# A graph network on one core: all eight experts of 32 tiles run on PE beside the relation gathers

## The chip, the cores and the metric

One core of a Trainium2 chip runs the whole network in one launch. The metric is device time in microseconds, lower is better. The kernel before was run three times.

## The reference

Four layers act on x, 6250 nodes by 256 values, each adding its output to x: graph attention over 100,000 edges, a feed-forward layer with one expert per node, a relational layer, and a last feed-forward layer. The change concerns the last two:

```python
# relations: 16 relations, one weight per edge
transformed = jnp.einsum('ni,rio->rno', h, weight)          # h = layernorm(x)
msg = transformed[rel_type, src] * norm
out = jax.ops.segment_sum(msg, dst, num_segments=h.shape[0])
# last layer: two of eight experts, chosen once for all nodes by the mean over the nodes
logits = jnp.mean(x, axis=1) @ Wr + br                      # x = layernorm(x)
...
h = gelu(einsum('nd,edf->enf', xf, W1) + b1)                # 8 experts, 256 -> 512
y = einsum('enf,efd->end', h, W2) + b2                      # 512 -> 256
out = einsum('ne,end->nd', w_dense, y)                      # two weights differ from 0
out = layer_norm(out + x, gamma, beta)                      # then x + out
```

The mean over the nodes has one row, so the same two experts with the same two weights serve every node. Which two is known only when the relational layer has summed all nodes.

## The kernel before

The nodes, sorted into an order of degrees, make 49 tiles of 128 (NT); D is 256, KD is 2. The stages are functions that run one after another, each ending in a barrier of all engines: search_and_project and attention (both unchanged), relations, choose_two and feed_forward. Attention leaves x in DRAM (x_moved) and a table `transformed` in DRAM, the 16 transforms of each node. `p.rec` holds the 49 tiles of x in SBUF from relations on.

relations goes through the tiles in order, with three buffers of 32 columns (BUFFERS, in_rounds). Column j of a tile holds, for each of its 128 nodes, the row of `transformed` of the node's j-th edge. POOL issues one indirect DMA of 128 rows of 1 KB for each column that the tile needs (L1335), once the tile's indices (`idx_ready`) are there and its buffer is free (`used`). When a tile's columns have landed (`gathered`, against a count loaded from `until_i`), ACT copies the indices of the tile three further on (L1377), and DVE multiplies each column with its weight and adds it to PSUM bank 0 (L1409, L1410). Ahead of that DVE loads the tile's count of items (L1298) and its landing count (L1304), and copies its weights to `now` (L1415). After the last column it adds the sum to the tile of `p.rec` (L1459), frees the buffer (L1460), takes the moments (L1461, L1462) and copies them to `p.ms` (L1463). A Chain makes each step of DVE that needs the one before wait for it. PE has nothing to do in relations.

choose_two takes the roots of all variances (L1519), runs 49 x 2 matmuls of one column each on PE to sum the normed tiles (L1504; each leaves two records), and from the mean computes the two experts `two_i` and their weights `two_w`.

feed_forward loads the two experts, scales w2 by the two weights (L1739), and goes through 12 groups of four tiles and one of one: DVE norms (L1751), PE transposes (L1646), ACT copies (L1688), PE multiplies by W1 (`into`, L1652), ACT takes the gelu (L1694), PE multiplies by W2 over both experts (`outof`, L1661), DVE takes the output from PSUM and adds the normed x and b2 (L1772, L1775), norms again (L1776 to L1795), adds x (L1798), and POOL scatters the tile to `out` (L1718).

Of the kernel before, what the change touches and what calls it, by code (L numbers as in the profile page):

```python
# [16 lines left out]
F32 = mybir.dt.float32  # L17
# [42 lines left out]
E1, H1 = 8, 512  # L60
CAPACITY = float(-(-N_NODES * 5 // (4 * E1)))
# [38 lines left out]
class Program:  # L100
    def __init__(self, nc, ctx, a):
# [24 lines left out]
        self.ms = self.keep("ms", [P, NT, 4], F32)  # L126
        self.passed = self.sem("passed")
# [4 lines left out]
        self.x_moved = nc.dram_tensor("x_moved", (NP, D), F32, kind="Internal").ap()  # L132
        self.transformed = nc.dram_tensor("transformed", (NP * RELS, D), F32, kind="Internal").ap()
# [1126 lines left out]

def relations(p: Program):
# [3 lines left out]
    BUFFERS = 3  # L1265
    ROUNDS = NT // BUFFERS
    assert ROUNDS * BUFFERS + 1 == NT
    with p.phase() as ctx:
        def sb(n, s, d):
            return ctx.enter_context(nc.sbuf_tensor(n, s, d))  # L1270

        key_i = sb("rel_key_i", [P, NT + BUFFERS, WIN], I32)
        weight = sb("rel_weight", [P, NT, WIN], F32)
        idx = [sb(f"rel_idx{b}", [P, WIN], I32) for b in range(BUFFERS)]
        rows = [sb(f"rel_rows{b}", [P, WIN, D], F32) for b in range(BUFFERS)]
        now = sb("rel_now", [P, WIN], F32)
        until = sb("rel_until", [1, 3, NT], F32)
        until_i = sb("rel_until_i", [1, NT], I32)
# [5 lines left out]
        stats, moments = sb("rel_stats6", [P, 6], F32), sb("rel_moments", [P, 2], F32)  # L1284
        steps_m = p.sem("rel_steps_m")
        tables, step, x_in = p.sem("rel_tables"), p.sem("rel_step"), p.sem("rel_x_in")
        t_key, t_typ = (sb(n, [P, JCOL], I32) for n in ("rt_key", "rt_typ"))
        t_src = sb("rt_src", [P, JCOL], I32)
        t_h = sb("rt_h", [P, JCOL, HT], F32)
        t_named, t_ranks = p.sem("rel_t_named"), p.sem("rel_t_ranks")  # L1290
        idx_ready, gathered, used = ([p.sem(f"rel_{x}{b}") for b in range(BUFFERS)] for x in ("idx_ready", "gathered", "used"))
        added = p.sem("rel_added")
        t_at, t_window, t_idx, t_rows, t_done, t_steps, t_begin = (
            p.sem(f"rel_t_{x}") for x in ("at", "window", "idx", "rows", "done", "steps", "begin"))
        block = ctx.enter_context(nc.Block())
# [7 lines left out]
        def landed(eng, t):  # L1303
            return eng.value_load(until_i[0:1, bass.ds(t, 1)], min_val=16, max_val=16 * WIN * (ROUNDS + 1))  # L1304

        def in_rounds(eng, tile):
            with eng.Fori(0, ROUNDS) as i:
                for b in range(BUFFERS):
                    tile(i, b, BUFFERS * i + b)
            tile(ROUNDS, 0, BUFFERS * ROUNDS)  # L1310

# [5 lines left out]

        @block.sync
        def _(sp):
            sp.dma_start(p.rec[:], p.x_moved.rearrange("(t q) d -> q t d", q=P)).then_inc(x_in, 16)  # L1320

        @block.gpsimd
        def _(pool):
            pool.memset(rows[0][:, COLS1[0]:, :], 0.0).then_inc(used[0], 1)
            pool.wait_ge(tables, 1)

            def tile(i, b, t):
                n, n1 = items(pool, t), items1(pool, t)
                pool.wait_ge(idx_ready[b], i + 1)
                pool.wait_ge(used[b], i + 1)  # L1330
                p.alone(pool)

                def gather(s):
                    for j in range(AT1[s], AT1[s] + COLS1[s]):
                        pool.indirect_dma_start(out=rows[b][:, j, :], out_offset=None, in_=p.transformed[:],  # L1335
                                                in_offset=bass.IndirectOffsetOnAxis(ap=idx[b][:, j:j + 1], axis=0))\
                            .then_inc(gathered[b], 16)

                in_order(pool, n1, gather, slots=SLOTS1)
                with pool.If(n > SLOTS):  # L1340
                    c0 = tail_base(pool, t)
                    with pool.Fori(SLOTS, n) as k:
# [13 lines left out]
                        for j in range(JCOL):  # L1356
                            pool.indirect_dma_start(out=rows[b][:, j, :], out_offset=None, in_=p.transformed[:],
                                                    in_offset=bass.IndirectOffsetOnAxis(ap=t_idx_i[:, j:j + 1], axis=0))\
                                .then_inc(t_rows, 16)
# [3 lines left out]
            in_rounds(pool, tile)  # L1363

        @block.scalar
        def _(act):
            act.activation(rows[1][:, COLS1[0]:, :].rearrange("q j (m c) -> q (j m) c", c=P),
                           spread(p.ones[:], 1, [P, (WIN - COLS1[0]) * KD, P]), ACT.Copy, scale=0.0).then_inc(used[1], 1)
            act.wait_ge(tables, 1)
            for b in range(BUFFERS):  # L1370
                act.activation(idx[b][:], key_i[:, b, :], ACT.Copy).then_inc(idx_ready[b], 1)

            def tile(i, b, t):
                until = landed(act, t)
                act.wait_ge(gathered[b], until)
                p.alone(act)
                act.activation(idx[b][:], key_i[:, bass.ds(t + BUFFERS, 1), :].rearrange("q o j -> q (o j)"),  # L1377
                               ACT.Copy).then_inc(idx_ready[b], 1)

            in_rounds(act, tile)  # L1380

        @block.vector
        def _(dve):
            chain = Chain(p, dve, step)
            chain(dve.tensor_copy(key_i[:, 0:NT, :], p.win[:, 0:NT, 0:WIN]))
            chain(dve.memset(key_i[:, NT:, :], 0))
            chain(dve.tensor_copy(until[:, 0, :], p.items1[:]))
            chain(dve.tensor_scalar(until[:, 0, :], until[:, 0, :], float(SLOTS1), 16.0 * COLS1[1], ALU.min, ALU.mult))
            chain(dve.tensor_scalar(until[:, 0, :], until[:, 0, :], 16.0 * (COLS1[0] - COLS1[1]), None, ALU.add))
            chain(dve.memset(until[:, 1, :], 0.0))  # L1390
            for b in range(BUFFERS):
                chain(dve.tensor_tensor_scan(until[:, 2, b::BUFFERS], until[:, 0, b::BUFFERS], until[:, 1, b::BUFFERS], 0.0,
                                             ALU.add, ALU.add))
            chain(dve.tensor_copy(until_i[:], until[:, 2, :]))
            chain(dve.tensor_tensor(weight[:], spread(p.count[:, 0:WIN], 1, [P, NT, WIN]),
                                    spread(p.info[:, DEG, :], 2, [P, NT, WIN]), ALU.is_lt))
            dve.tensor_tensor(weight[:], weight[:], p.win[:, 0:NT, WIN:2 * WIN], ALU.mult).then_inc(tables, 1)
            dve.wait_ge(tables, 1)
            dve.memset(rows[2][:, COLS1[0]:, :], 0.0).then_inc(used[2], 1)
            chain_k, chain_m, chain_b = (Chain(p, dve, x) for x in (t_steps, steps_m, t_begin))  # L1400
            TAIL_STEPS = 9

            total = p.bank[0][:, 0:D]

            dve.wait_ge(x_in, 16)
# [6 lines left out]
            def tile(i, b, t):  # L1412
                n = items(dve, t)
                until = landed(dve, t)
                chain_m(dve.tensor_copy(now[:], weight[:, bass.ds(t, 1), :].rearrange("q o j -> q (o j)")))  # L1415
                dve.wait_ge(gathered[b], until)
                p.alone(dve)

                def item(s):
                    for j in range(COLS[s]):  # L1420
                        at = AT[s] + j
                        add(rows[b][:, at, :], now[:, at:at + 1], at == 0).then_inc(added, 1)
                        dve.wait_ge(added, at + 1)
# [5 lines left out]
                with dve.If(n > SLOTS):  # L1429
# [4 lines left out]
                    with dve.Fori(SLOTS, n) as k:  # L1434
# [13 lines left out]
                        for j in range(JCOL):  # L1448
                            ins = add(rows[b][:, j, :], t_w[:, j:j + 1])
                            if j < JCOL - 1:  # L1450
                                chain_k(ins)
# [7 lines left out]
                chain_m(dve.tensor_tensor(tile_row(p, t), total, tile_row(p, t), ALU.add))  # L1459
                dve.sem_inc(used[b], 1)  # L1460
                chain_m(dve.bn_stats(stats[:], tile_row(p, t)))  # L1461
                chain_m(dve.bn_aggr(moments[:], stats[:]))  # L1462
                chain_m(dve.tensor_copy(p.ms[:, bass.ds(t, 1), 0:2].rearrange("q o c -> q (o c)"), moments[:]))  # L1463
                chain_m.back(5)

            in_rounds(dve, tile)


def choose_two(p: Program):
# [4 lines left out]
    with p.phase() as ctx:  # L1474
        def sb(n, s, d):
            return ctx.enter_context(nc.sbuf_tensor(n, s, d))

        weight = sb("weight2", [P, NT], F32)
        scaled = sb("scaled2", [P, NT], F32)
# [6 lines left out]
        rooted, weight_ready, means_ready, w_in, summed, mean_ready, logits_done, steps, exp_ready, exp_done, pair_ready, spread_done = (  # L1486
            p.sem(f"two_{x}") for x in ("rooted", "weight_ready", "means_ready", "w_in", "summed", "mean_ready", "logits_done", "steps",
# [11 lines left out]
        def _(pe):  # L1499

            pe.wait_ge(weight_ready, 1)
            for t in range(NT):
                for k in range(KD):
                    ins = pe.matmul(p.bank[k][:, 0:1], p.rec[:, t, k * P:(k + 1) * P], weight[:, t:t + 1],  # L1504
                                    start=(t == 0), stop=(t == NT - 1))
# [19 lines left out]
        def _(dve):  # L1525
# [10 lines left out]
            for k in range(KD):  # L1536
                ins = dve.tensor_tensor(sums[:, k:k + 1], p.bank[k][:, 0:1], means[:], ALU.subtract)
# [323 lines left out]
```

## Time and profile before

| | |
|---|---|
| time, median of 3 runs | 4078.91 us (4077.39 to 4085.51) |
| the profiled execution: own time, span | 4084.75 us, 4083.0 us |
| mean granted TensorE clock | 0.752 |
| share of the span busy: PE, DVE, ACT, POOL | 54%, 43%, 730.1 of 4083.0 us, 43% |
| records: PE, DVE, ACT, POOL | 7603, 3842, 1456, 1827 |
| DMA | 382.68 MB, 94 GB/s over the span |

The shares are means over stages that differ. The views by stage, further on, show which engine works in which.

### The profile page before, as it was taken

How to read it: one execution, taken by the hardware profiler on the slowest of the kernel's cores; microseconds unless marked ns; L12 is line 12 of the kernel's file. 1: busy time of each engine (PE TensorE's matmuls, PEld its weight loads, DVE VectorE, ACT ScalarE, POOL GpSimd, SP SyncE). 2: the span in 40 equal slices, each digit the busy share in tenths (PEclk: the TensorE clock that was granted, in tenths of full speed). 3: DMA queues.
4: the chain of work that ended last, by engine and by line, in shares of the span. 5: the costliest groups of instructions: out<-in, count | busy, mean ns of one | idle time of the engine just before them, and what ended most of it. 6: DMA issues, size and time to landing. Idle time of an engine off the chain costs nothing. (4 is left out here: it accounts for less than half of the span.)

```text
span 4083.0 us, 33492 instructions
## 1 busy us (share of the span) xinstructions
PE 2187.7 (54%) x7603; PEld 1370.7 (34%) x7603; DVE 1744.1 (43%) x3842; ACT 730.1 (18%) x1456; POOL 1755.7 (43%) x1827
## 2 busy tenths in 40 slices
PE   2526888888877877666667970000000000048996
PEld 2414555554544444444334630000000000045665
DVE  4664444444434544334444013444344443433454
ACT  1211322322222222222222330000000000003331
POOL 4474434343443344444442016666676666600111
PEclk7758989998888888888878985555555555559998
DMA  5642333333333333333332243333333333300000
GB/s 162 176 112 66 117 100 108 111 114 98 107 107 103 107 106 107 104 102 104 102 101 89 75 150 101 86 95 90 91 98 92 93 89 90 97 25 13 15 17 26
DMA packets 195917, 382.68 MB, mean 94 GB/s; under 512 B 46330, under 2 KB 88786, under 8 KB 195858
## 3 DMA queue, kind: packets, MB, share of 16 engines
q0 software_dynamic: 84736, 232.41, 20.8%
q1 hardware_dynamic: 111122, 149.64, 10.6%
q8 instruction: 19, 0.31, 0.0%
q14 instruction: 40, 0.33, 0.0%
HBM read 252.14 MB, written 129.75 MB: 94 GB/s over the span
## 5 line engine op out<-in xcount | busy, mean ns | idle before, releaser
L802 POOL DMA_INDIRECT gat_rows<-h_table,idx x799 | 779.5, 976 | 1112.5 <-DVEq L1195 860.8
L1335 POOL DMA_INDIRECT rel_rows<-transformed,rel_idx x799 | 755.3, 945 | 385.6 <-issue 274.2
L1020 PE MATMUL bank<-tr_wr,tr_xt 128*128 128x512 f32 x1568 | 790.6, 643 | 230.4 <-ACT tr_xt L866 142.2
L1504 PE MATMUL bank<-weight,rec 128*128 128x1 f32 x196 | 42.0, 352 | 1186.8 <-DVE weight L1530 1186.8
L987 PE MATMUL bank<-mo_xt,mo_w 128*128 128x256 f32 (+1 forms) x1600 | 463.4, 412 | 77.1 <-issue 62.9
L1020 PEld LDWEIGHTS bank<-tr_wr,tr_xt 128*128 128x128 f32 x1568 | 314.4, 205 | 560.3 <-issue 407.9
L1410 DVE SCALAR_TENSOR_TENSOR bank<-rel_rows,rel_now,bank 128x256 f32<-128x256 f32 x823 | 403.0, 490 | 206.9 <-DVE bank L1410 127.6
L1174 DVE TENSOR_TENSOR gat_rows<-gat_rows 128x1024 f32<-128x1024 f32 (+1 forms) x169 | 254.5, 1530 | 473.4 <-DVEq L1165 442.3
L1504 PEld LDWEIGHTS bank<-weight,rec 128*128 128x128 f32 x196 | 41.9, 333 | 1187.6 <-DVE weight L1530 1187.6
L895 ACT ACTIVATE tr_row<-bank 128x512 f32<-128x512 f32 x392 | 232.4, 597 | 1067.9 <-PE bank L1020 523.6
L1005 PE MATMUL bank<-mo_w,mo_ht 128*128 128x256 f32 x1568 | 392.4, 393 | 57.4 <-issue 57.1
L987 PEld LDWEIGHTS bank<-mo_xt,mo_w 128*128 128x128 f32 x1600 | 302.5, 202 | 229.0 <-issue 181.3
L1005 PEld LDWEIGHTS bank<-mo_w,mo_ht 128*128 128x128 f32 x1568 | 310.1, 198 | 120.8 <-issue 78.1
L886 ACT ACTIVATE mo_ht<-bank,mo_b 128x256 f32<-128x256 f32 (+1 forms) x400 | 165.1, 464 | 487.1 <-remote 203.9
L1377 ACT ACTIVATE rel_idx<-rel_key_i 128x32 int32 (+1 forms) x49 | 11.2, 229 | 1126.2 <-DMA rel_rows<-transformed,rel_idx 1055.6
L1179 DVE TENSOR_TENSOR gat_rows<-gat_rows 128x1056 f32<-128x1056 f32 x169 | 211.7, 1253 | 1.7
L1718 POOL DMA_INDIRECT out<-ff_z,ff_at x49 | 48.8, 995 | 359.5 <-DVE ff_z L1798 348.5
L1104 DVE SCALAR_TENSOR_TENSOR tr_x<-bank,tr_x 128x256 f32 (+1 forms) x49 | 18.6, 419 | 375.2 <-DMA h_table<-hrow 249.9
L1652 PE MATMUL bank<-ff_xt,ff_w 128*128 128x512 f32 (+1 forms) x416 | 172.9, 574 | 6.9 <-ACT ff_xt L1688 6.9
L1661 PE MATMUL bank<-ff_w,ff_gt 128*128 128x256 f32 x784 | 171.3, 379 | 0.0
L1661 PEld LDWEIGHTS bank<-ff_w,ff_gt 128*128 128x128 f32 x784 | 148.8, 190 | 25.1 <-issue 5.5
L1415 DVE COPY rel_now<-rel_weight 128x32 f32 (+1 forms) x49 | 10.2, 208 | 296.2 <-issue 296.2
(276 smaller groups left out, 1965.9 us busy)
## 6 DMA issues: line engine op xcount, KB each, us to landing
transformed<-tr_row SPq DMA_DIRECT2D x392, 256.0 KB
gat_rows<-h_table,idx POOLq DMA_INDIRECT x799
rel_rows<-transformed,rel_idx POOLq DMA_INDIRECT x799
h_table<-hrow SPq DMA_DIRECT2D x49, 132.0 KB, 2.1
records<-xa SPq DMA_DIRECT2D x49, 132.0 KB
rec<-x_moved SPq DMA_DIRECT2D x1, 6272.0 KB
x_moved<-tr_x SPq DMA_DIRECT2D x24, 256.0 KB
tr_wr<-L_gnn_weight SPq DMA_DIRECT2D x2, 2048.0 KB
```

The lines of the kernel that those rows point to most:

```text
L802: pool.indirect_dma_start(out=rows[:, column(u, j), :], out_offset=None, in_=p.h_table[:], in_offset=bass.IndirectOffsetOnAxis(ap=idx[u][: ...
L886: ins = act.activation(ht[:, b % HALF, 0:n * P], p.bank[2 + k % 2][:, h * PT:h * PT + n * P], ACT.Relu, bias=b1[:, b:b + 1])
L895: act.activation(trow[c % SLOTS_T][:], p.bank[6 + c % 2][:], ACT.Copy).then_inc(evacuated, 1)
L987: ins = pe.matmul(to[h], w1[:, kd, b * P:(b + 1) * P], xt[:, kd, 0:n * P], start=(h == 0 and kd == 0), stop=(h == 1 and kd == KD - 1))
L1005: ins = pe.matmul(p.bank[4 + u][:, 0:D], ht[:, b % HALF, u * P:(u + 1) * P], w2[:, b, :], start=(b == 0), stop=False)
L1020: ins = pe.matmul(p.bank[6 + c % 2][:], xt2[:, k, u * P:(u + 1) * P], wr[:, k, m * CW:(m + 1) * CW], start=(k == 0), stop=(k == KD - 1))
L1174: dve.tensor_tensor(m[:, :, :, 0:HEAD_DIM], m[:, :, :, 0:HEAD_DIM], m[:, :, :, HEAD_DIM:HW].broadcast_to([P, COLS[s], HEADS, HEAD_DIM]), A ...
L1179: dve.tensor_tensor(total, total, columns(u, JCOL, 2 * JCOL) if s == 0 else part(s), ALU.add).then_inc(summing, 1)
L1335: pool.indirect_dma_start(out=rows[b][:, j, :], out_offset=None, in_=p.transformed[:], in_offset=bass.IndirectOffsetOnAxis(ap=idx[b][:, j: ...
L1410: return dve.scalar_tensor_tensor(total, row, w, total, ALU.mult, ALU.add)
L1652: ins = pe.matmul(p.bank[2 + ef % 4][:, 0:tiles * P], w1[:, ef // F, k, (ef % F) * P:(ef % F + 1) * P], xt[slot][:, k, 0:tiles * P], start ...
L1661: ins = pe.matmul(p.bank[6 + j % 2][:, 0:D], gt[slot][:, ef, j * P:(j + 1) * P], w2[:, ef, :], start=(ef == 0), stop=(ef == EF - 1))
```

## The change

The first 32 tiles (DONE = 8 groups of 4) get their last layer while relations runs, with all eight experts, because the two are not known yet. The other 17 (TAIL) are left to feed_forward.

- relations, gathers: the three buffers become one of 48 columns that two tiles share, the odd tile from the other end (`column`); columns 16 to 31 are shared. POOL waits at a tile's first column for the sum of the tile two before, and at column 16 for that of the one before. DVE copies the indices. The tables of keys and weights go; DVE computes a tile's weights from its degree.
- relations, after a sum: DVE adds beta to x and SP stores that to x_moved. For each pair of tiles DVE computes the inverse roots in 13 short steps (`inverse_root`) and three more.
- relations, the experts: SP loads the weights of all eight. ACT norms four tiles, stores them (xn_table), and copies the transposed ones, summing their columns (`accum_out`). PE transposes, and alternates `into` of one expert with `outof` of the one before. ACT takes the gelus, copies each 128x256 output from PSUM to one of eight buffers and issues its store to `ys`: 256 stores of 128 KB.
- `p.rec` shrinks to 32 tiles; the 17 of the tail are loaded over the first ones.
- choose_two: PE sums 17 tiles only; the root, the reciprocal and the weights are there already.
- feed_forward: 8 batches of done tiles and 5 of the tail, in the order d0 d1 d2 t0 d3 d4 t1 d5 d6 t2 d7 t3 t4. For a done batch SP loads two experts' outputs, the normed x, and x + beta, 512 KB each; POOL adds b2; DVE combines. The tail goes over PE as before, with POOL adding b2 and beta. ACT's square root gives way to `inverse_root`.

```diff
+def inverse_root(chain, dve, var, v, h, i, r):
+    chain(dve.tensor_scalar(v, var, EPS, None, ALU.add))
+    chain(dve.tensor_scalar(h, v, -0.5, None, ALU.mult))
+    chain(dve.tensor_scalar(i, v.bitcast(I32), 1, None, ALU.arith_shift_right))
+    chain(dve.tensor_scalar(r.bitcast(I32), i, -1.0, float(0x5F3759DF), ALU.mult, ALU.add))
+    for n in range(3):
+        chain(dve.tensor_tensor(v, r, r, ALU.mult))
+        chain(dve.tensor_tensor(v, v, h, ALU.mult))
+        chain(dve.scalar_tensor_tensor(r, v, 1.5, r, ALU.add, ALU.mult))
...
-        rows = [sb(f"rel_rows{b}", [P, WIN, D], F32) for b in range(BUFFERS)]
+        rows = sb("rel_rows", [P, WIDTH, D], F32)
...
+                    if s == 0:
+                        pool.wait_ge(summed, t + 1)
+                        p.alone(pool)
...
+                    if AT1[s] == SHARED:
+                        pool.wait_ge(summed, t + 2)
+                        p.alone(pool)
...
+            def into(g, e, f):
+                n = e * F + f
...
+                at_least(pe, gelued, g * LOCAL + n - 1)
+                for k in range(KD):
+                    ins = pe.matmul(p.bank[3 + n % 2][:], w1[:, e, k, f * P:(f + 1) * P], xt[:, k, :], start=(k == 0), stop=(k == KD - 1))
+                ins.then_inc(hidden, 1)
...
+            def group(g, last=False):
+                for e in range(E1):
+                    for f in range(F):
+                        into(g, e, f)
+                        if e >= 1:
+                            outof(g, e - 1, f)
...
+            def evacuate(g, e, j):
+                m, b = e * G + j, e % 2 * G + j
+                act.wait_ge(stored[b], 16)
+                act.sem_inc(stored[b], -16)
+                act.wait_ge(made, 1)
+                act.sem_inc(made, -1)
+                act.activation(y[:, b, :], p.bank[5 + m % 3][:, 0:D], ACT.Copy).then_inc(kept, 1)
+                act.wait_ge(kept, 1)
+                act.sem_inc(kept, -1)
+                act.sem_inc(taken, 1)
+                act.dma_start(ys[e, bass.ds(g * G + j, 1)].rearrange("o q d -> (o q) d"), y[:, b, :]).then_inc(stored[b], 16)
...
+                if not tail:
+                    dve.wait_ge(x3_out[u], 16)
+                    dve.sem_inc(x3_out[u], -16)
+                    dve.tensor_tensor(x3b[u][:], x, beta[:], ALU.add).then_inc(x3b_ready, 1)
...
+            for t in range(TAIL):
                 for k in range(KD):
...
+                if kind == "done":
+                    s = b % 2
+                    pool.wait_ge(loaded[s], 16 * 4 * (loads(b) + 1))
+                    for j in range(G):
+                        pool.tensor_tensor(xd[s][:, j, :], xd[s][:, j, :], b2[:, 0, :], ALU.add).then_inc(based, 1)
```

## Rows read from the trace of the kernel before

**Rows 1.** Windows by stage: us; busy us of each engine; granted clock; DMA share; GB/s.

```profile
core 0: us, PE busy (x) PEld busy (x) DVE busy (x) ACT busy (x) POOL busy (x), PEclk, DMA share, GB/s
...
2430.40:2475.00 44.60, 0.00 (x0) 0.00 (x0) 27.56 (x43) 6.25 (x6) 29.50 (x27) 0.50 0.69 216
...
2430.40:3610.00 1179.60, 0.00 (x0) 0.00 (x0) 511.98 (x1130) 17.02 (x53) 760.56 (x800) 0.50 0.33 94
...
3610.00:3665.50 55.50, 43.23 (x204) 42.97 (x204) 6.93 (x39) 3.56 (x6) 0.04 (x1) 0.50 0.01 1
...
3665.50:3690.00 24.50, 6.25 (x15) 3.27 (x16) 8.53 (x27) 3.43 (x6) 2.19 (x4) 0.53 0.33 108
...
3690.00:4056.00 366.00, 351.32 (x1285) 233.32 (x1283) 166.88 (x503) 121.02 (x188) 39.91 (x40) 1.00 0.04 15
...
4056.00:4083.00 27.00, 0.00 (x0) 0.00 (x0) 10.59 (x34) 0.29 (x1) 8.86 (x9) 0.50 0.12 44
```

**Rows 2.** Chain that ended last, last stage: start, us, engine, tile, line, count.

```profile
3703.67 13.99 PE bank L1652 x32
...
3717.66 13.81 PE bank L1661 x64
```

**Rows 3.** Groups by form, relations: count | busy, mean ns | idle before.

```profile
L1335 POOL DMA_INDIRECT rel_rows<-transformed,rel_idx x799 | 755.3, 945 | 385.6 <-issue 274.2 <-DVEq L1460 105.9 <-remote 5.4
...
L1415 DVE COPY rel_now<-rel_weight 128x32 f32 x48 | 10.0, 209 | 294.6 <-issue 294.6
```

**Rows 4.** Timeline of POOL, first and last of 799 gathers: start, duration, idle before.

```profile
2443.11 0.95 POOL L1335 DMA_INDIRECT rel_rows<-transformed,rel_idx  x1 [7.46 <-issue]
...
3575.59 0.94 POOL L1335 DMA_INDIRECT rel_rows<-transformed,rel_idx  x1 [0.30 <-issue]
```

**Rows 5.** Timeline of DVE in relations: start, duration, idle before.

```profile
2490.59 0.21 DVE L1463 COPY ms<-rel_moments 128x2 f32 x1 [0.73 <-DVE rel_moments L1462]
...
2507.39 0.41 DVE L1415 COPY rel_now<-rel_weight 128x32 f32 x1 [16.59 <-issue]
...
2516.51 0.42 DVE L1459 TENSOR_TENSOR rec<-bank,rec 128x256 f32 x1 [1.31 <-issue]
...
2519.30 0.17 DVE L1463 COPY ms<-rel_moments 128x2 f32 x1 [0.73 <-issue]
...
2643.51 0.31 DVE L1415 COPY rel_now<-rel_weight 128x32 f32 x1 [1.64 <-issue]
...
2644.52 8.04 DVE L1410 SCALAR_TENSOR_TENSOR bank<-rel_rows,rel_now,bank 128x256 f32<-128x256 f32 x15
...
2656.71 0.18 DVE L1415 COPY rel_now<-rel_weight 128x32 f32 x1 [1.65 <-issue]
```

**Rows 6.** Sequencer's register operations of line L1304: ns min/median/max, first to last.

```profile
L1304 ACTq FUSED_REGOPS  x81: 46/152/161, 2441.3 to 3539.0; - x81
...
L1304 DVEq FUSED_REGOPS  x49: 183/690/1396, 2454.3 to 3588.9; - x49
```

**Rows 7.** Group of choose_two's matmuls, from the page.

```profile
L1504 PE MATMUL bank<-weight,rec 128*128 128x1 f32 x196 | 42.0, 352 | 1186.8 <-DVE weight L1530 1186.8
```

**Rows 8.** Groups by form, last stage.

```profile
L1776 DVE BATCH_NORM_STATS2 ff_stats<-ff_y 128x6 f32<-128x256 f32 x49 | 21.0, 428 | 7.2 <-DVE ff_y L1775 0.2
...
L1777 DVE BATCH_NORM_AGGREGATE ff_ms<-ff_stats 128x2 f32<-128x6 f32 x49 | 8.9, 182 | 7.1
...
L1741 DVE SCALAR_TENSOR_TENSOR ff_b<-ff_b,two_w 128x256 f32<-128x256 f32 x1 | 0.5, 484 | 0.0
...
L1694 ACT ACTIVATE ff_gt<-bank,ff_b 128x512 f32<-128x512 f32 x96 | 66.0, 687 | 98.8 <-PE bank L1652 93.7 <-issue 5.1
...
L1688 ACT ACTIVATE ff_xt<-bank 128x256 f32<-128x256 f32 x49 | 16.4, 381 | 149.3 <-PE bank L1646 149.3
...
L1718 POOL DMA_INDIRECT out<-ff_z,ff_at x49 | 48.8, 995 | 359.5 <-DVE ff_z L1798 348.5 <-issue 11.0
```

**Rows 9.** Group of POOL's additions of two tiles, whole run.

```profile
L312 POOL TENSOR_TENSOR shared<-win,fields 128x1029 f32<-128x1029 f32 x7 | 18.9, 2706 | 66.0 <-DVE win L423 66.0
```

More of the change, by code:

```diff
@@ L1365, in _ @@
         @block.scalar
         def _(act):
[L1367 to L1378, printed above, removed]
@@ new lines, in copies, with gelu @@
+            def copies(g):
+                act.wait_ge(turned, 1)
+                act.sem_inc(turned, -1)
+                for k in range(KD):
+                    ins = act.activation(xt[:, k, :], p.bank[1 + k][:], ACT.Copy, accum_out=p.sums[:, bass.ds(g * KD + k, 1)])
+                ins.then_inc(copied, 1)
+            def gelu(g, e, f):
+                n = e * F + f
+                act.wait_ge(hidden, 1)
+                act.sem_inc(hidden, -1)
+                act.activation(ht[:, e % 2 * F + f, :], p.bank[3 + n % 2][:], ACT.Gelu, bias=b1[:, n:n + 1]).then_inc(gelued, 1)
@@ new lines, in group @@
+            def group(g, last=False):
+                for e in range(E1):
+                    for f in range(F):
+                        gelu(g, e, f)
+                        if e >= 1:
+                            evacuate(g, e - 1, f)
+                    if e >= E1 - G and not last:
+                        norm(g + 1, e - (E1 - G))
+                if not last:
+                    copies(g + 1)
+                for j in range(G):
+                    evacuate(g, E1 - 1, j)
+            act.sem_inc(xn_out, 16)
@@ L1382, in _ @@
+            for s in stored:
+                act.sem_inc(s, 16)
+            for j in range(G):
+                norm(0, j)
+            copies(0)
+            group(0)
+            with act.Fori(1, GROUPS - 1) as g:
+                group(g)
+            group(GROUPS - 1, True)
+            act.wait_ge(xn_out, 16)
+            for s in stored:
+                act.wait_ge(s, 16)
         @block.vector
@@ L1391, in _ @@
[L1391 to L1401, printed above, removed]
+            dve.memset(rows[:, WIDTH // 2:WIDTH - COLS1[0], :], 0.0).then_inc(cleared, 1)
+            chain(dve.memset(p.win[:, NT:, :], 0.0))
+            for u in range(2):
+                ins = dve.scalar_tensor_tensor(until[:, u::2], p.count[0:1, 0:PAIRS + 1 - u], -32.0, p.until_i[:, u::2], ALU.mult, ALU.add)
@@ L1457, in tile @@
                         chain_k.back(TAIL_STEPS)
[L1459 to L1466, printed above, removed]
+                x = tile_row(p, slot)
@@ L1588, in feed_forward @@
     nc, a = p.nc, p.a
-    G, PAIRS = 4, NT // 8
-    assert PAIRS * 2 * G + 1 == NT
     F = H1 // P
     EF = 2 * F
+    TAILS = [(s, min(s + G, TAIL)) for s in range(0, TAIL, G)]
+    BATCHES = []
+    ready = list(range(GROUPS))
+    for n, tail in enumerate(TAILS):
+        share = -(-GROUPS * (n + 1) // (len(TAILS) - 1)) + (n < len(TAILS) - 2)
+        while ready and GROUPS - len(ready) < share:
+            BATCHES.append(("done", ready.pop(0)))
+        BATCHES.append(("tail", n))
     with p.phase() as ctx:
@@ new lines, in feed_forward, with size, units, loads @@
+        loaded = [p.sem(f"ff_loaded{s}") for s in range(2)]
+        stored = [p.sem(f"ff_stored{s}") for s in range(2)]
+        block = ctx.enter_context(nc.Block())
+        def size(kind, n):
+            return G if kind == "done" else TAILS[n][1] - TAILS[n][0]
+        def units(b):
+            return sum(size(*BATCHES[i]) for i in range(b))
+        def loads(b):
+            return sum(1 for i in range(b) if BATCHES[i][0] == "done" and i % 2 == b % 2)
+        def loads_of(b):
+            return G * sum(1 for i in range(b) if BATCHES[i][0] == "done")
@@ L1730, in _ @@
+            for g in range(len(TAILS)):
+                norm(g)
+            act.wait_ge(b1_turned, 1)
+            act.activation(b1[:], p.bank[7][:, 0:EF], ACT.Copy).then_inc(b1_ready, 1)
+            act.wait_ge(b1_ready, 1)
+            for g in range(len(TAILS)):
+                copies(g)
+                gelus(g)
         @block.vector
         def _(dve):
-            first = Chain(p, dve, setup)
-            for s in (normed, taken, varied, finished):
-                dve.sem_inc(s, U)
```

579 lines of the change are left out of this document (349 added, 230 removed).

## The prediction

> **What bounds the kernel now.** I read the windows by stage first [rows 1]. The reader is to see three stretches after attention: relations, 1179.60 us with PE busy 0; choose_two, 55.50 us with PE busy 43.23; and the last stage, 24.50 + 366.00 + 27.00 = 417.5 us, whose middle has PE busy 351.32 of 366.00. So PE idles for 1.18 ms and then bounds 0.37 ms: the change fills the idle stretch with work of the full one.
>
> The last stage is PE's: the chain alternates 13.99 us of L1652 and 13.81 us of L1661 [rows 2], 27.8 us for four tiles by two experts; with the transposes it is 366.00 / 12.25 groups = 29.9 us.
>
> What sets relations is read next. POOL issues 799 gathers, 755.3 us busy, and idles 385.6 us between, of which 105.9 us before the release of a buffer by DVE (L1460) [rows 3]. From the first to the last gather are 3575.59 - 2443.11 = 1132.5 us [rows 4]; one gather with the usual 0.30 us gap is 0.945 + 0.30 = 1.25 us, so 799 would take 999. Some 135 us are lost to DVE. Why DVE holds POOL, with only 511.98 us busy [rows 1], is in its timeline [rows 5]: one tile of 16 columns takes 2656.71 - 2643.51 = 13.2 us with 1.65 us of idle time before its header copy (L1415); another of 12 columns takes 2519.30 - 2490.59 = 28.7 us, of which 16.59 us before the header. Nothing is waited for there ("issue"). The sequencer rows say what it is [rows 6]: the register operation behind the header (L1304) has a median of 690 ns on DVE and 152 ns on ACT. So while POOL gathers without pause, DVE's register, branch and semaphore instructions are slow at times. The mean idle before the header is 294.6 / 48 = 6.1 us [rows 3], so the slow share is about (6.1 - 1.65) / (16.59 - 1.65) = 0.3.
>
> **The change part by part.** *The experts in relations.* A group of four tiles by eight experts costs PE 4 x 27.8 + 2 = 113 us at the clock of rows 2, and eight groups 905 us. The start needs four sums: tile 3 was summed at 2516.51 [rows 5], 86 us into the stage; with the root and the norms about 95. PE would end at 95 + 905 = 1000 us, before the 1179.60 that the gathers take. ACT must keep up: per PE step (one into and one outof, 27.8 / 8 = 3.5 us) it does one gelu of 0.687 us and one copy of 0.381 [rows 8], about ten semaphore and register instructions at 0.152 [rows 6], and one issue of a store: 2.6 us without the issue, which leaves 0.9 for it. So the experts cost nothing here, hidden by the gathers, with some 170 us of slack; without that cover they cost 905. The weights of eight experts (8.4 MB), x, the stored sums, norms and outputs (256 stores of 128 KB, 33.6 MB) add some 50 MB to 1180 us, or 42 GB/s on top of 94, under the 216 GB/s that the start of the stage moved [rows 1]; I charge nothing.
>
> *DVE in relations.* It takes over the index copy (0.2 us) and adds x + beta (0.43) for 32 tiles; the copy of moments goes (-0.19), and 16 short dependent steps come in per pair of tiles, 8 per tile at 0.182 [rows 8] plus a gap of some 0.03, 1.7 us. That is +2.1 us per tile, and I count about 28 sequencer instructions per tile where there were 20. A fast tile goes from 13.2 to 15.3 us, still under POOL's 16.3 x 1.25 = 20.4. A slow tile: the 28.7 us of 12 columns is 11.1 + 17.6 of slowness (a fast tile less four adds of 8.04 / 15 = 0.54 [rows 5]); 17.6 x 28 / 20 = 24.6, so with 16 columns 40 us against 31 before. Its excess over POOL's 20.4 is 19.6 against 10.6. With 0.3 x 49 = 14.5 slow tiles, the excess is 284 against 154, and the 135 us lost now are close to the latter: so +130 if slow spells stay as long. The two-tile buffer lets POOL run ahead by one tile where it had two; but a longer hold also pauses POOL, and fast tiles follow its pauses in the timeline. Bounds: nothing surfaces and POOL is never held, 999 us for the gathers, -120; or every added operation surfaces, 49 x (2.1 + 0.3 x 7.0) = +206, say +200. Between 0 and +130 I take the middle, +65, and +10 for the root and norm of the last tile after the last sum, 16 short steps and their sequencer. **Relations +75.**
>
> *The removed tables* (weight and key, a few us at the start) go against the wait for the half-cleared buffer: nothing. x comes as 4.2 MB in place of 6.4, then 2.2 MB once five groups are normed, some 300 us ahead of tile 32: nothing.
>
> *choose_two.* 196 passes of 0.214 us (42.0 / 196) [rows 7] become 68, since ACT's copies sum the rest: -27.4; the square root, its table and the reciprocal go and two small DVE steps come: **-28**. Bounds -25 and -32.
>
> *The last stage.* PE has 17 tiles, 4.25 x 29.9 = 127 us, so DVE's track decides. A done tile: four scalar_tensor_tensor at 0.484, one bn_stats at 0.428, one aggregate at 0.182 [rows 8], 2.55, x 32 = 81.5. A tail tile: one addition at 0.43 and two of 0.484 in place of the four, 2.0, x 17 = 34. Thirteen batches with 17 short dependent steps of 0.2: 44. With the scaling of w2, 162 us. Ahead of it lie 2.1 MB of weights and the first batch's 2.1 MB at 216 GB/s, 19 us, and about 9 for the issues and POOL's first additions: 28. Later batches load 2.1 MB, 10 us, while DVE works 13 on one. POOL adds b2 and beta 66 times: the nearest row is 2706 ns for 1029 columns [rows 9], 0.67 for 256, 44 us, and 49 scatters of 0.995 + 0.30 [rows 8], 64 us: 108, not the bound. I put 15 us for DVE waiting on POOL (bounds 0 and 44) and 9 after the last combine (a third of the last 27.00 window). 28 + 162 + 15 + 9 = 214, **-204**. Bounds: -235 (everything overlaps) and -165 (POOL's additions and the loads surface).
>
> In the sum of 162 the 66 POOL additions run beside DVE's two-input steps. No row of this case has such a pair. The Trainium skill ("SBUF — State Buffer", section "Who interferes with whom") says that a VectorE instruction with two SBUF inputs contends with a GpSimd instruction that reads SBUF; by it the term is the upper bound, 44, and the whole 29 us later.
>
> *Sum* on the profiled execution, whose own time is 4084.75 (span 4083.0): 4084.75 + 75 - 28 - 204 = 3927.8. The median of the runs is 4078.91, 5.8 lower: **3922**.
>
> **The rivals.** *(1) DVE surfaces little:* slow spells shorten by POOL's own pauses and relations stay within 30 us of before: 3847 (3815 to 3877). For it: 15.3 is under 20.4 in a fast tile. Against: 0.3 of the tiles are slow now. *(2) POOL is not held:* PE's and ACT's new work changes nothing, but shorter leads end the spells early, -60 to -120: 3727 to 3787. For it: the 135 us lost. Against: DVE has more instructions, not fewer. *(3) More than 150 us surface:* 3997 to 4077, if each pair's root waits are all slow.
>
> *(4) The other side: PE becomes the bound of relations.* PE's clock is 1.00 in the window where it is busy 351.32 of 366.00, and 0.50 in choose_two, busy 43.23 of 55.50 [rows 1], that is 2.4 against 1.2 GHz. In relations it waits for ACT and sits idle for sums at first. At 0.50 throughout, eight groups take 1810 us, PE ends at 95 + 1810 = 1905, and the total is 4084.75 + 730 - 28 - 204 - 5.8 = 4577. It decides from the point where relations last 232 us longer, 1412: PE's track of 905 grown to some 1316, 165 us a group, 45% more. For it: each step alternates two and three banks behind ACT. Against: the last stage alternates too and is at 1.00. The Trainium skill ("TensorE: Matmul & The Clock Gate", section "A second HAM failure mode: psum-queue depth-cycling") tells of a kernel whose small idle times between matmul groups, cycling PSUM banks, made the clock swing and cost throughput. The row of 366.00 us does not agree: banks are cycled there at 1.00.
>
> **How the numbers follow.** Forecast (relations +30 to +150) 0.45; rival 1 0.22; rival 2 0.17; rival 3 0.06; rival 4 and anything else at the old time or above 0.10. The likeliest case alone gives 3877 to 3997. For 8 in 10: rival 2 down to 3740 leaves some 0.05 below, and up to 4030 some 0.13 above with rival 4. 0.2% (8 us) is about what a measurement of this kernel tells from no change; by it faster 0.90, same 0.02, slower 0.08.
>
> **What would show it.** Relations' window near 1255 with PE busy about 900 at a clock of 1.00, done some 200 us before the last gather; POOL idle before the gathers for DVE's sums above 105.9, in spells; the idle before the header above 6.1 on the mean; choose_two near 27; the last stage near 214 with DVE, not PE, in the chain. It is wrong if PE's granted clock in relations is under about 0.7, if ACT's steps exceed 3.5 us, if POOL's gaps vanish, or if the last batches wait for loads.

## The result, and the profile after

The changed kernel took 4390.7 us (median of 8 runs, 4384.07 to 4398.08) against 4075.08 for the kernel before (8 runs): ratio 1.077, 95% interval 1.0751 to 1.0789. It is slower by 316 us where I forecast 3922, outside the range of 3740 to 4030. The chips of the runs below differ by up to 1.5% (the kernel before took 4015 to 4075 on them), so each run is compared with the kernel before on its own chip.

The windows by stage (relations, choose_two, last stage; columns as in [rows 1]) say where:

```profile
2418.00:4153.20 1735.20, 997.08 (x3137) 633.35 (x3138) 581.09 (x1558) 302.10 (x580) 755.56 (x799) 0.78 0.31 93
4153.20:4179.90 26.70, 15.89 (x76) 15.65 (x76) 5.99 (x37) 3.38 (x8) 0.00 (x0) 0.50 0.01 1
4179.90:4378.90 199.00, 134.80 (x467) 89.89 (x467) 153.77 (x456) 38.13 (x67) 97.32 (x115) 0.82 0.40 130
```

Against [rows 1]: relations 1735.2 in place of 1179.6 (+555.6), choose_two 26.7 in place of 55.5 (-28.8), the last stage 199.0 in place of 417.5 (-218.5), and the unchanged stages ahead 12.4 shorter. The sum, +295.9, is the difference of the spans (4378.9 and 4083.0). All of the loss is in relations.

The windows of PE's eight groups, from the first transpose of each to the next:

```profile
2498.30:2728.50 230.20, 121.86 (x360) 74.14 (x360) 114.62 (x313) 36.55 (x69) 136.03 (x144) 0.77 0.37 106
2728.50:3056.20 327.70, 139.67 (x392) 85.72 (x392) 150.95 (x413) 36.82 (x72) 201.36 (x213) 0.70 0.37 106
3056.20:3236.80 180.60, 122.28 (x393) 77.21 (x393) 51.88 (x136) 37.35 (x72) 65.25 (x69) 0.84 0.27 79
3236.80:3353.30 116.50, 113.20 (x392) 74.76 (x392) 0.00 (x0) 37.47 (x72) 0.00 (x0) 0.99 0.12 41
3353.30:3663.20 309.90, 129.89 (x393) 81.16 (x393) 124.17 (x326) 36.91 (x72) 181.47 (x192) 0.70 0.35 104
3663.20:3914.40 251.20, 138.46 (x392) 85.44 (x392) 100.53 (x261) 36.91 (x72) 121.95 (x129) 0.74 0.29 86
3914.40:4029.30 114.90, 111.55 (x392) 73.63 (x392) 0.00 (x0) 37.46 (x72) 0.00 (x0) 1.00 0.12 41
4029.30:4149.00 119.70, 119.66 (x424) 81.08 (x424) 0.00 (x0) 36.66 (x71) 0.00 (x0) 0.99 0.13 42
```

Every group does the same work, but for 32 matmuls that the first leaves to the next. Where POOL is busy 0.00 a group takes 115 to 120 us, near the forecast 113. Where POOL gathers it takes up to 328. ACT is busy 37 us in each, so it is not ACT's work that grew. The five groups with gathers take 1300 us, five like the mean of the other three would take 585, so 715 us are too much. PE's busy time is 652 us against 574 for five at that mean; these 78 us are the lower clock's part (0.70 to 0.84), and the other 637 are idle time. The timelines of PE and of ACT show it:

```profile
2600.63 1.89 PE L1458 MATMUL bank<-ex_w,ex_ht 128*128 128x256 f32 x8
2619.67 3.78 PE L1449 MATMUL bank<-ex_xt,ex_w 128*128 128x512 f32 x4 [17.15 <-ACT ex_ht L1518]
```

```profile
2607.71 0.38 ACT L1526 ACTIVATE ex_y<-bank 128x256 f32<-128x256 f32 x1 [12.70 <-issue]
2608.28 0.34 ACTq L1530 DMA_DIRECT2D ys<-ex_y  x1
2618.93 0.69 ACT L1518 ACTIVATE ex_ht<-bank,ex_b 128x512 f32<-128x512 f32 x1 [10.84 <-issue]
...
4061.51 0.69 ACT L1518 ACTIVATE ex_ht<-bank,ex_b 128x512 f32<-128x512 f32 x1 [1.34 <-ACTq L1517]
```

PE's matmuls end at 2602.5 and PE waits for a gelu. That gelu waits for nothing that the profile shows ("issue"): the `hidden` it needs was computed before 2602.5, and ACT passes its wait at 2618.8. With POOL idle the same line starts 1.34 us after ACT's last work (4061.51).

The trace tells this for all 512 waits of ACT on PE in the eight groups. Count a wait as late from the end of the matmul that it needs, or from the end of ACT's instruction before it, whichever is later. Then 72 passed more than 3 us late, most of them 5 to 21, 805 us in all. PE's waits for a gelu (L1449) passed within 1.6 us. So, beside gathers, ACT's waits on PE pass late, and PE, whose own waits do not, stands still for ACT.

DVE and POOL, from the waits of relations and, in the first line, of the start of choose_two:

```profile
DVE means L1733 <- PEq L160: 257.4, 1, 257.4
DVE rec L1637 <- DMA rec<-x_moved: 199.1, 1, 199.1
...
DVE rel_now L1588 <- issue: 126.9, 49, 16.4
```

```profile
POOL rel_rows L1394 <- DVEq L1638: 442.3, 25, 208.4
```

The load of the tail's x waits until ACT has normed the fifth group (3353.32), which comes late with PE's groups, so DVE stands still for 199.1 us and POOL for 208.4 behind it.

### The profile page after: what moved, and what is told of

It is laid out like the page before. It is cut to its first block and busy times, and to the rows that moved or that the text cites. A ratio compares the mean times of both kernels' runs of the same rounds, so it can differ in the third digit from the quotient of the medians.

```text
span 4378.9 us, 40049 instructions
## 1 busy us (share of the span) xinstructions
PE 2933.2 (67%) x9780; PEld 1825.1 (42%) x9780; DVE 1778.7 (41%) x4161; ACT 928.3 (21%) x1855; POOL 1798.9 (41%) x1888
## 5 line engine op out<-in xcount | busy, mean ns | idle before, releaser
L1449 PE MATMUL bank<-ex_xt,ex_w 128*128 128x512 f32 x1024 | 534.7, 652 | 397.5 <-ACT ex_ht L1518 213.3
L1458 PE MATMUL bank<-ex_w,ex_ht 128*128 128x256 f32 x2048 | 518.9, 401 | 162.4 <-ACT ex_ht L1518 72.5
L1458 PEld LDWEIGHTS bank<-ex_w,ex_ht 128*128 128x128 f32 x2048 | 415.3, 204 | 338.3 <-issue 176.6
L1449 PEld LDWEIGHTS bank<-ex_xt,ex_w 128*128 128x128 f32 x1024 | 208.6, 208 | 582.0 <-issue 344.5
L1518 ACT ACTIVATE ex_ht<-bank,ex_b 128x512 f32<-128x512 f32 x256 | 175.1, 686 | 571.3 <-ACTq L1517 406.4
L1526 ACT ACTIVATE ex_y<-bank 128x256 f32<-128x256 f32 x256 | 97.8, 382 | 723.7 <-ACTq L1525 535.6
L1881 POOL TENSOR_TENSOR ff_xd<-ff_xd,ff_b 128x256 f32<-128x256 f32 x32 | 24.2, 784 | 361.8 <-DMA ff_x<-x_moved 361.8
L1438 PE MATMUL bank<-ident,ex_xn 128*128 128x128 f32 x64 | 12.1, 351 | 172.7 <-ACTq L1504 92.3
```

The lines of the kernel that those rows point to most:

```text
L1449: ins = pe.matmul(p.bank[3 + n % 2][:], w1[:, e, k, f * P:(f + 1) * P], xt[:, k, :], start=(k == 0), stop=(k == KD - 1))
L1458: ins = pe.matmul(p.bank[5 + m % 3][:, 0:D], ht[:, e % 2 * F + f, j * P:(j + 1) * P], w2[:, e * F + f, :], start=(f == 0), stop=(f == F - 1))
L1518: act.activation(ht[:, e % 2 * F + f, :], p.bank[3 + n % 2][:], ACT.Gelu, bias=b1[:, n:n + 1]).then_inc(gelued, 1)
```

## The experiments

Theories: **S**, ACT's issue of a store per output; **T**, its waits that take back; **Q**, the length of POOL's queue (its sequencer runs some ten gathers ahead); **R**, the rate of the gathers; **D**, their traffic. In the expectation of e15, S stands for something else, the share of time in which POOL executes. "Groups" are PE's groups of four tiles in relations. The edits are shown in part; `...` marks a cut.

### Not the stores, not the take-back

e1_few_stores:

```diff
...
+                if j == G - 1:
+                    act.dma_start(yg[e, bass.ds(g, 1)].rearrange("o q j d -> (o q) j d"), y[:, e % 2 * G:(e % 2 + 1) * G, :]).then_inc(stored[e % 2], 16)
```

> The changed kernel with one store of 512 KB per four outputs, 64 in place of 256, and two waits for landed stores in place of eight per pair of experts. Theory Q (while POOL's sequencer has some ten gathers queued ahead of its engine, the instructions of every other sequencer come late, ACT's by 5 or 10 us at a time): the stores are not the cause, PE's groups beside the gathers still take over 200 us, total 4300 to 4440. Theory S (ACT's issue of a store per output is what stalls it): a quarter of the issues, so a group beside the gathers falls under 150 us and the total under 4100.

e2_no_take_back:

```diff
...
-                act.wait_ge(made, 1)
-                act.sem_inc(made, -1)
+                act.wait_ge(made, g * LOCAL + m + 1)
...
```

> The changed kernel with ACT's waits on PE (hidden, made) against growing constants, its eight groups written out, in place of waits for one that take it back. Theory Q: no change, 4300 to 4440. Theory T (the wait that also subtracts passes late when PE adds at the same time): the stalls go, groups of about 120 us beside the gathers, total 3850 to 4000.

4306.87 and 4297.09 us, 1.071 and 1.068 of the kernel before; the first six groups took 242, 305, 178, 115, 281, 260 and 224, 321, 181, 113, 284, 258. Both S and T fall.

### A short queue and a slow rate

e3_short_queue (e5 and e6 have 1 and 2 in place of 4; e7 has 8, and the three lines eight times; e9 and e10 have 2 and 3, in the first 38 tiles only):

```diff
...
                     for j in range(AT1[s], AT1[s] + COLS1[s]):
+                        if j % 4 == 0:
+                            pool.memset(scrap[:], 0.0).then_inc(paced, 1)
+                            pool.wait_ge(paced, 1)
+                            pool.sem_inc(paced, -1)
                         pool.indirect_dma_start(out=rows[:, column(u, j), :], out_offset=None, in_=p.transformed[:],
```

> The changed kernel, but POOL puts a memset of one column ahead of every fourth gather of relations and its sequencer waits for it, so that never more than four gathers are queued. The gathers, the bytes and all other work stay; POOL has 200 short memsets more, some 0.4 us each with the wait, 80 us. Theory Q: ACT's and PE's stalls go, a group takes about 120 us beside the gathers as it does without them, relations 1150 to 1300, total 3820 to 3970. Theories S and T, and theory D (the gathers' traffic itself is what slows the others): the stalls stay, total 4350 to 4480.

> The kernel before with the same short queue in relations alone. Theory Q: DVE's idle time before its header copy falls from 6.1 us on the mean to under 2.5, POOL waits little for buffers, and the 80 us of memsets go against up to 120 us won: 4000 to 4090. Theory D: the slow headers stay, and the memsets add to them: 4120 to 4180.

e3 took 4101.24 us, 1.020 of the kernel before: better than the change, but the stalls stay in part, which none of the theories had forecast. The windows from 2520 to 2720 of the change, of e3 and of the queue of two (e6):

```profile
2520.00:2720.00 200.00, 97.19 (x298) 60.46 (x298) 97.12 (x272) 27.24 (x53) 118.41 (x125) 0.76 0.36 105
```

```profile
2520.00:2720.00 200.00, 151.19 (x473) 95.72 (x472) 105.38 (x283) 44.62 (x86) 131.37 (x174) 0.88 0.42 123
```

```profile
2520.00:2720.00 200.00, 195.96 (x697) 130.30 (x695) 92.21 (x254) 65.38 (x127) 122.62 (x186) 1.00 0.45 130
```

e4 (the edit in the kernel before) took 4043.5, 1.005: DVE's idle time before its header fell from 6.1 to 92.9 / 49 = 1.9 us and POOL no longer waited for DVE, but the memsets cost as much:

```profile
DVE rel_now L1420 <- issue: 92.9, 49, 7.5
```

> The changed kernel with the memset and the wait ahead of every gather of relations: never more than one gather is queued, and a gather every 1.6 to 1.9 us in place of 1.25. With a queue of four (a gather per 1.41 us in the bursts) PE's groups beside the gathers fell from 230, 328, 310 and 251 us to 162, 275, 242 and 183. Theory R (the gathers and the counts that PE posts to ACT share something that a gather per 1.25 us nearly fills, so the rate decides): the stalls go, groups of 115 to 130 us, relations set by the gathers at 1300 to 1500, total 3960 to 4130. Theory Q (the length of POOL's queue decides): the same groups. A theory by which any gather in flight makes ACT late: groups over 200, total over 4250.

> The same ahead of every second gather, about 1.5 us per gather. Theory R: between the queue of four and the queue of one, groups of 120 to 170 us beside the gathers, total 3950 to 4080. Theory Q: groups of 115 to 130, total 3850 to 3950.

> The changed kernel with eight memsets and waits in a row ahead of every eighth gather: bursts of eight gathers at the full 1.25 us, 10 us, and pauses of 3 to 4 us. Mean time per gather about 1.7 us, as with the queue of one. Theory R: the posts that wait in a burst pass in the pause, groups of 125 to 180 us, total 4000 to 4150. Theory Q: a queue of eight is longer than the four that still stalled, groups as long as there or longer, 180 to 280, total 4150 to 4350.

e5 took 4220.2 (1.036, the gathers themselves now last 1557 us), e6 3959.2 (0.972), e7 3959.75 (0.972). In e6 PE is busy 195.96 of 200 us beside the gathers, at a clock of 1.00. e7 has a queue of eight at the full pitch, with pauses, and its groups are 113 to 127: against Q. Its waits are not all on time: 32 of ACT's passed 3 to 5.9 us late, toward the end of a burst of eight, and the pause ended the delay. In e5 and e6 none was more than 0.9 us late.

### What of a gather does it

e8_quarter_rows leaves out three quarters of each gathered row. e14_half_rows, whose edit is not shown, leaves out the rows of the upper 64 partitions. The edit of e8:

```diff
...
-                        pool.indirect_dma_start(out=rows[:, column(u, j), :], out_offset=None, in_=p.transformed[:],
+                        pool.indirect_dma_start(out=rows[:, column(u, j), 0:D // 4], out_offset=None, in_=quarters[:],
...
```

> The changed kernel with gathers of 256 bytes per row in place of 1 KB, from a quarter-width view of the same table: three quarters of each gathered row are left out (the sums take what lies in the buffer), the count of gathers, of their descriptors and of POOL's instructions stays. If the bytes of the gathers hold up PE's posts, the stalls go: groups of 115 to 130 us, total 3850 to 4000. If POOL's work or the count of descriptors does, they stay: groups over 200 us, total 4250 to 4400.

> The changed kernel with gathers of 64 rows in place of 128, for the lower 64 partitions; the sums of the other half of the nodes are left out. Number of gather instructions as before. If rows per us decide and a gather still takes near 1.25 us, the stalls go: groups of 112 to 130 us, total 3850 to 3980. If instructions decide, groups stay over 200 us, total over 4250. If a gather gets shorter in step (0.7 to 0.8 us), both rates are as they were or higher, the stalls stay while gathers run, but gathers pause more often for DVE: groups of 130 to 200 us, total 3900 to 4150.

4401.15 us (1.080) and 4375.06 (1.088), groups up to 309 and 310. A gather took 945 ns with a quarter of the bytes and 900 with half the rows. In e8's window the core moved 41 GB/s where the change moved 105, and PE was busy 99.61 of 200 us, where it was 97.19: D falls.

```profile
2520.00:2720.00 200.00, 99.61 (x280) 60.05 (x280) 96.87 (x275) 24.50 (x46) 122.98 (x130) 0.75 0.17 41
```

Bytes and rows are not what counts; what is left is the gather instructions themselves.

### Rate against queue

e13_slow_rate_long_queue (a memset of 384 columns ahead of every second gather, in four buffers; the wait is for the memset four before), e15_two_busy_pauses (e6 with a memset of 1000 columns), e16_two_no_idle (the memset of one column and the wait for the one before it, ahead of every gather; e17 ahead of every second). The lines of e16:

```diff
...
+                            pool.wait_ge(paced, 1)
+                            pool.sem_inc(paced, -1)
+                            pool.memset(scrap[:], 0.0).then_inc(paced, 1)
```

> The changed kernel with a memset of 384 columns ahead of every second gather of relations, in four buffers in turn; the sequencer waits only for the memset four before, so up to eight gathers may be queued, and POOL is busy in place of idle between pairs. Mean time per gather 1.5 to 1.7 us. Theory R (the rate of the gathers decides): groups of 112 to 130 us, total 3930 to 4020. Theory Q (the length of the queue, eight, decides): groups over 200 us, total over 4150.

> The queue of two with a memset of 1000 columns in place of one ahead of every second gather: the queue stays at two, a gather takes about 2.1 us, and POOL executes about 71% of the time where the plain queue of two had 64%, the unpaced kernel 76% and the queue of four 69%. Theory Q (length of the queue): no stalls, groups of 112 to 140 us, the last by waiting for DVE's sums. Theory S (the share of time in which POOL executes): ACT's gaps of over 3 us come back, over 300 us of them while gathers run, groups of 150 to 280 us.

> The changed kernel with a one-column memset ahead of every gather of relations; the sequencer waits for the memset before that, so at most two gathers are queued while POOL keeps busy, about 1.45 us per gather. Theory Q (queue): groups of 112 to 125 us, gathers of relations in some 1170 us, total 3800 to 3900. Theory R (a rate over 1.6 us is needed): groups of 130 to 250 us as at 1.46 and 1.52, total 3950 to 4150.

> The same ahead of every second gather: up to four queued, about 1.37 us per gather. Theory Q: between the queue of two and the queue of eight, groups of 160 to 280 us, total 4050 to 4200. Theory R: more than at 1.46 us, 200 to 330, total 4150 to 4350.

The runs that change the pace, by the mean time between gathers. The second column is the time per gather in which POOL executes neither a gather nor a memset. Both are taken from the 61st to the 501st gather, waits of over 5 us left out:

| run | us per gather | POOL idle per gather, us | most queued | groups beside gathers, us | time, of the kernel before |
|---|---|---|---|---|---|
| the change | 1.26 | 0.31 | some 12 | 181 to 328 | 1.077 |
| e17 | 1.32 | 0.34 | 4 | 156 to 297 | 1.050 |
| e13 | 1.43 | 0.26 | 8 | 229 to 321 | 1.073 |
| e16 | 1.43 | 0.42 | 2 | 133 to 221 | 1.025 |
| e3 | 1.46 | 0.49 | 4 | 129 to 275 | 1.020 |
| e10 | 1.52 | 0.53 | 3 | 130 to 179, then full rate | 1.000 |
| e7 | 1.62 | 0.56 | 8, with pauses | 113 to 127 | 0.972 |
| e6 | 1.63 | 0.63 | 2 | 112 to 118 | 0.972 |
| e5 | 1.96 | 0.90 | 1 | 113 to 133 | 1.036 |
| e15 | 2.06 | 0.63 | 2 | 113 to 146 | 1.061 |

```profile
2520.00:2720.00 200.00, 137.28 (x407) 85.13 (x406) 106.51 (x293) 38.55 (x76) 140.57 (x265) 0.82 0.40 118
```

A queue of two did not remove the stalls at 1.43 us (e16, the line above: PE busy 137.28 of the 200 us), so Q alone falls; a queue of eight with pauses did little harm at 1.62. e15 shows that a POOL which is busy some 70% of the time (137.51 of 200 us) does no harm if the gathers are 2.06 us apart. Between 1.52 and 1.62 us per gather the long stalls go.

e13 stands against R as it was put. It was built to run at 1.5 to 1.7 us and ran at 1.43, and its total is the one that Q had forecast. It is far worse than e16 at the same rate. POOL's idle time per gather puts e13 where it belongs: 0.26 us, the least of all. From there the stalls shrink with it, e16 and e3 aside, to 0.56 us (e7), and are gone at 0.63 (e6 and e15, at rates of 1.63 and 2.06). No run varied the idle time alone: e13 and e16 differ in the queue as well, eight and two. So it is shown that pacing the gathers removes the stalls, and that the memsets of e13, which fill the pauses, do not; whether the idle time, the rate or both decide is not shown.

### A version that beats both

e9 paces every second gather of the first 38 tiles, e10 every third, e11 is e9 with the same lines in attention ahead of every second gather, e12 has them in attention alone, in the kernel before.

> The queue of two for the first 38 tiles of relations only, the last 11 at the full rate. With the queue of two throughout PE's last group ended some 300 us ahead of the last gather, so the last 11 tiles' 180 gathers gain 0.38 us each, 68 us, less what DVE then holds them up. Theory R: groups stay at 112 to 118 us, total 3875 to 3945 where the queue of two throughout gave 3959, so 4 to 5% under the kernel before.

> The same with the memset and wait ahead of every third gather, a rate between the 1.46 us of every fourth (groups up to 275 us) and the 1.63 of every second (118). Theory R with a limit near 1.6: some stalls come back, groups of 120 to 180 us, total 3850 to 3960. If 1.52 us is slow enough, groups stay under 120 and the total is under that of every second, 3820 to 3880.

> The kernel of two then full, with the memset and wait ahead of every second gather of attention as well. In attention ACT stands still for 15 to 20 us in each burst of gathers, in the kernel before too. Theory R: ACT keeps up, PE's pauses there go, and attention, some 1800 us of which PE is busy 80 to 90%, gains 50 to 200 us: 3700 to 3870. If attention waits for its gathers and DVE more than for ACT, it loses up to 100: 3900 to 4030.

> The kernel before with the memset and wait ahead of every second gather of attention only. By theory R the same 50 to 200 us as in the changed kernel: 3875 to 4025; if the gathers bound attention, 4080 to 4180.

Each was compared with the kernel before on one chip, from 4 runs of e9, e11 and e12, 10 of e10 and 13 of the kernel before: e9 3964.94 us, ratio 0.9745 (0.9721 to 0.9769); e10 4063.98, 1.000 (0.9984 to 1.0016); e11 3563.99, **0.8767** (0.8748 to 0.8787); e12 3675.52, 0.9045 (0.9025 to 0.9065). e9 and e10 miss their forecasts. In e9 the late tiles have more columns, so the full rate began in PE's last group, which took 284 us, and DVE held POOL 72.4 us; relations ended as in e6. In e10 groups of 130 to 179 us were followed by two of 282 and 206 at the full rate. The gains of e11 and e12 were larger than expected. From the start of attention's gathers to its end, the kernel before and e12:

```profile
176.00:2430.40 2254.40, 1703.33 (x5678) 1024.25 (x5678) 933.75 (x1862) 541.41 (x1051) 873.20 (x897) 0.85 0.35 105
```

```profile
176.00:2017.20 1841.20, 1579.86 (x5678) 973.11 (x5678) 925.68 (x1862) 543.02 (x1051) 1067.89 (x1309) 0.93 0.43 128
```

The stretch with the same 5678 matmuls takes 413 us less. The change itself, with pacing, is then worth 0.8767 / 0.9045 = 0.969, 3.1%. Pacing relations in the kernel before (e4) gained nothing, so e12 is the fair one to compare e11 with.

## Why the prediction was wrong

**The step that failed** is "So the experts cost nothing here, hidden by the gathers, with some 170 us of slack". PE's work was sized right (113 us a group against 115 to 120 without gathers). ACT's busy time was too (37 us a group, where 32 gelus and 32 copies at 0.687 and 0.381 are 34). Left out was that ACT's waits on PE pass late while POOL gathers. PE's track took 4149 - 2498 = 1651 us in place of 905, 6.4 us a step of ACT in place of 3.5; that ACT's steps exceed 3.5 us was one of the prediction's own signs of being wrong. I had priced ACT's step with sequencer instructions at 0.152 us [rows 6], taken where ACT waited for DMA only, not for PE. Pacing the gathers (e6) brings the groups to 112 to 118, PE's track to 924 us, and relations to a time that the gathers set. Why a dense stream of gathers delays these waits stays open.

**The trace of before had the evidence**, in the other stage with gathers beside PE and ACT. These are its waits of ACT in attention:

```profile
ACT tr_row L895 <- PE bank L1020: 523.6, 266, 9.8
ACT tr_row L895 <- DMA h_table<-rank_row: 512.2, 45, 26.7
```

and one of the 45 in its timeline of ACT:

```profile
1638.29 0.60 ACT L895 ACTIVATE tr_row<-bank 128x512 f32<-128x512 f32 x1 [17.29 <-DMA h_table<-rank_row]
```

This copy out of PSUM doesn't wait for a store of `h_table` of an earlier stage, which was issued once, at 145.5 us: the name is that of a semaphore event, and the wait is a stall, in 23 of the 45 of 10 to 27 us. In e11 its like is gone (546.2 us for PE with a longest of 5.8, and 48.9 for DMA). I read PE's speed from windows without gathers and never asked what PE and ACT do beside a burst.

**Rival 4** had the right consequence and the wrong mechanism. It said that PE's track decides from 1316 us on, and it did at 1651. But it laid that on the clock. The clock is 0.99 to 1.00 (2.4 GHz) in the groups without gathers, which cycle the same banks, and 0.70 to 0.84 in those where PE stands still for ACT; its own price is 78 of the 746 us. The swing of the clock that the Trainium skill tells of ("TensorE: Matmul & The Clock Gate", section "A second HAM failure mode: psum-queue depth-cycling"), from small idle times between matmul groups that cycle PSUM banks, is not what happened: from 2520 to 2720 of e6 the same cycling runs at 1.00 beside the gathers.

**DVE in relations, +75.** DVE waited 257.4 us for PE at the end of the stage and 199.1 for x, so its own track was 1735 - 257 - 199 = 1279, +99: right in kind, a quarter too small. The reason given is only half right: the idle time before the header fell to 126.9 / 49 = 2.6 us, where I expected above 6.1, and POOL's waits for DVE, without the 208.4, rose from 105.9 to 234.

**The tail's x at nothing** failed too: not 300 us ahead but 199.1 late. It cost nothing in the end, since PE was later still.

**choose_two** was right, -28.8 for -28. **The last stage**, -218.5 for -204, was right in size, in part by luck. Until 4251 its chain runs over the load of the weights and the tail's first batch on PE, and only from there over DVE. It has three waits of 7.7 to 9.4 us for x, some 25 us together, which the forecast took as hidden; that the last batches wait for loads was one of its signs of being wrong. Against this, DVE's first combine began 19.0 us into the stage, not 28, and DVE was busy 153.8 us, not 162. DVE's wait for POOL was 16.4 us, but 12.8 of it came before the first combine, so 3.6 stand against the 15 that I took, and not 44:

```profile
L2009 DVE SCALAR_TENSOR_TENSOR ff_y<-ff_ye,two_w,ff_xd 128x256 f32<-128x256 f32 x32 | 19.1, 654 | 16.4 <-POOL ff_xd L1881 16.4
```

The mean of 654 ns, where the row of before has 484 [rows 8], mixes two cases: the 13 of these 32 steps that overlap an addition of POOL took 916 ns on the mean, the other 19 took 475. The Trainium skill ("SBUF — State Buffer", section "Who interferes with whom") says that a VectorE instruction with two SBUF inputs contends with a GpSimd instruction that reads SBUF, and this trace agrees. POOL's additions took 751 to 784 ns, not 670.

Three figures of the prediction are off by their own rows, without effect: the slack is 1179.6 - 1000 = 180 us, not 170; the lower bound of relations is 999 - 1132.5 = -133, not -120; and at half the clock relations last 1905 - 1179.6 = 725 us longer, not 730.

## What to carry to other kernels

Before hiding work beside another engine's stream, look in the trace for a stage where the two already run together, and compare windows with and without the stream there; a wait put down to something long done is a stall without a name, and 512 us of it is a lead. Here an engine that issued indirect DMAs almost without pause slowed the others without sharing their data, and fewer bytes did not help: a short pause after every two issues, which looks like a loss, gave 9.5% in the kernel before and, together with the change, 12.3%. The pauses that helped left POOL idle; memsets that filled them (e13) did not help. In a handshake between two engines such a delay of one stops both.

## What the runs showed of the hardware

- Beside a gather per 1.25 us from POOL, 72 of ACT's 512 waits on PE passed more than 3 us late, most of them 5 to 21. In 21 of 23 bursts the first late wait began 5 to 13 us into the burst. Some passed inside the burst, as at 2607.62 and 2618.84; the last of a burst passed mostly 5 to 7 us after the last gather. With 0.63 us of idle time per gather no wait was more than 0.9 us late (e6, e15); with 0.56 some were up to 5.9 us late (e7), with 0.53 and less longer stalls stayed.
- It doesn't depend on the bytes of a gather (256 or 1024 per row) nor much on its rows (64 or 128). What the gather instructions share with what PE tells ACT, these runs don't show.
- DVE's and POOL's own register operations were slow too: from 2400 to 3850 of the change 24 of DVE's 829 and 130 of POOL's 925 (loads of a count and branches among them) took over 0.5 us, in e6 2 and 3; none of ACT's or PE's did. In the kernel before, DVE's [rows 6] went with the same bursts, and pacing them (e4) took the idle time before the header from 6.1 to 1.9 us.
